# A pooled adjacency product with its gathered tiles transposed in another order

## The edit

B tile 0 is transposed before L tile 3 instead of after it, with four idle products ahead of each in place of fourteen ahead of L tile 3. B tile 1 is transposed after L tile 4 instead of after L tile 5. Half 0 of block 1 is run in three pieces of 5, 5 and 6 depth steps around L tiles 6 and 7, where it was two of 8 and 8, one before each. ScalarE's and VectorE's reads and the order of the banks follow.

```diff
             for rt in range(4):
+                if rt == 3:
+                    bk.plan("selB0_0", 4)
                 bk.plan(f"selL0_{rt}", 4)
-            bk.plan("selB0_0", 4)
             for c in range(2):
                 bk.plan(f"sel0_{c}_0", 1, [2 * c])
                 for rt in (4 + 2 * c, 5 + 2 * c):
                     bk.plan(f"selL0_{rt}", 4)
-                if c == 0:
-                    bk.plan("selB0_1", 4)
+                    if rt == 4:
+                        bk.plan("selB0_1", 4)
...
             for rt in range(4):
+                if rt == 3:
+                    sel_b0(0)
                 sel_l0(rt)
-            sel_b0(0)
             act.wait_ge(*at("pay_out", 0, 16))
-            for c in range(2):
-                for rt in (4 + 2 * c, 5 + 2 * c):
-                    sel_l0(rt)
-                if c == 0:
+            for rt in (4, 5, 6):
+                sel_l0(rt)
+                if rt == 4:
                     sel_b0(1)
-                sel0_out(c, [0])
+            sel0_out(0, [0])
+            sel_l0(7)
+            sel0_out(1, [0])
...
-            for rt in range(4):
+            for rt in range(8):
+                if rt == 3:
+                    sel_b0(0)
                 sel_l0_low(rt)
-            sel_b0(0)
-            for c in range(2):
-                for rt in (4 + 2 * c, 5 + 2 * c):
-                    sel_l0_low(rt)
-                if c == 0:
+                if rt == 4:
                     sel_b0(1)
...
                 if rt == 3:
-                    idle_product("selL0_3", 0, 14)
+                    idle_product("selB0_0", 0, 4)
+                    sel_b0(0)
+                    idle_product("selL0_3", 0, 4)
                 sel_l0(rt)
-            sel_b0(0)
             for rt in range(4):
                 for q in range(4):
                     bk.wait_read(pe, f"selL0_{rt}", q)
 
-            for c in range(2):
-                for i in range(2):
-                    sel_product(c, [0], (8 * i, 8 * i + 8))
-                    sel_l0(4 + 2 * c + i)
-                if c == 0:
-                    sel_b0(1)
+            sel_product(0, [0], (0, 8))
+            sel_l0(4)
+            sel_b0(1)
+            sel_product(0, [0], (8, 16))
+            sel_l0(5)
+            sel_product(1, [0], (0, 5))
+            sel_l0(6)
+            sel_product(1, [0], (5, 10))
+            sel_l0(7)
+            sel_product(1, [0], (10, 16))
             for rt in range(4, 8):
                 for q in range(4):
                     bk.wait_read(pe, f"selL0_{rt}", q)
```

## The program it belongs to

```python
def _augment(A):
    n = A.shape[0]
    I = jnp.eye(n, dtype=A.dtype)
    Aa = A + I
    return Aa @ Aa * (1.0 - I)

def _topk_pool(x, A, p):
    score = jnp.tanh(x @ p / jnp.linalg.norm(p))
    k = int(np.ceil(RATIO * x.shape[0]))
    vals, perm = jax.lax.top_k(score, k)
    xn = x[perm] * vals[:, None]
    An = A[perm][:, perm]
    return (xn, An, perm)

for i in range(1, DEPTH + 1):
    A2 = _augment(A)
    x, A, perm = _topk_pool(x, A2, pool_w[i - 1])
    x = _bn(jax.nn.relu(_gcn(x, A, conv_w[i], conv_b[i])), bn_g[i], bn_b[i])
```

## The kernel as it stood

| | us |
|---|---|
| time, median of 3 runs (lowest to highest) | 740.65 (738.33 to 741.41) |
| time of the profiled execution | 740.75 |
| span of the profiled execution | 739.0 |
| TensorE (PE) busy | 695.4 |
| VectorE (DVE) busy | 256.8 |
| ScalarE (ACT) busy | 215.4 |
| GpSimd (POOL) busy | 168.5 |
| PE share of the chain that ended last | 72% |

### Profiler output for the unedited kernel

How to read it: one execution, slowest core, us unless ns; L and a number is a source line. 1 busy time by engine, 2 the same in 40 slices (tenths; PEclk the granted TensorE clock), 3 DMA queues, 4 the chain that set the end, 5 groups by cost and what they waited for, 6 DMA issues and landing times.

```text
span 739.0 us, 9880 instructions
## 1 busy us (share of the span) xinstructions
PE 695.4 (94%) x3579; PEld 375.6 (51%) x3579; DVE 256.8 (35%) x689; ACT 215.4 (29%) x424; POOL 168.5 (23%) x156
## 2 busy tenths in 40 slices
PE   8999999999998999899999999987998889998998
PEld 4556554465544655444444446544554544444445
DVE  4766776043359633100000001160214135226601
ACT  3876633121117833101000002343023232112301
POOL 2999900000004417121100000013200370000000
PEclk9999999999999999999999997999999999999999
DMA  9556189999300862597445027829415595096601
GB/s 315 191 214 218 67 323 404 354 338 309 94 0 2 309 272 75 126 240 174 96 120 126 29 30 236 304 112 370 145 43 172 193 352 216 23 409 246 241 0 58
DMA packets 83910, 139.38 MB, mean 189 GB/s; under 512 B 37928, under 2 KB 63424, under 8 KB 80288
## 3 DMA queue, kind: packets, MB, share of 16 engines
q1 hardware_dynamic: 75936, 107.53, 43.8%
q0 software_dynamic: 7936, 31.34, 11.7%
HBM read 101.34 MB, written 48.00 MB: 202 GB/s over the span
## 4 chain that ended last, share of the span: by engine, by line
PE 72%; DVE 10%; DMA 7%; ACT 7%; issue 2%; POOL 1%; SPq 0%; DVEq 0%; ACTq 0%; POOLq 0%
PE ps L1872 22%; PE ps L1566 14%; PE ps L1523 7%; PE ps L1755 4%; PE ps L1951 4%; PE ps L1456 4%; PE ps L1519 3%; PE ps L1686 2%; PE ps L1704 2%; DMA a_rows<-big 2%; PE ps L1552 2%; ACT mid L921 1%; PE ps L1463 1%; DMA big<-adj_unit,perm 1%; DMA features<-big 1%
## 5 line engine op out<-in xcount | busy, mean ns | idle before, releaser
L1872 PE MATMUL ps<-big 128*128 (+1 forms) x768 | 166.7, 379 | 4.5 <-DVE big L1358 2.5
L1566 PE MATMUL ps<-big,mid 128*128 128x512 f16 (+1 forms) x576 | 127.1, 379 | 2.1 <-DVE mid L1082 1.7
L1872 PEld LDWEIGHTS ps<-big 128*128 (+1 forms) x768 | 74.9, 98 | 94.2 <-issue 5.0
L779 ACT ACTIVATE mid<-ps 128x512 f32<-128x512 f32 (+2 forms) x49 | 27.7, 590 | 236.7 <-PE ps L1872 139.5
L1566 PEld LDWEIGHTS ps<-big,mid 128*128 128x128 f16 (+1 forms) x576 | 56.0, 98 | 68.7 <-issue 4.6
L1099 DVE SCALAR_TENSOR_TENSOR big<-ps,big 128x512 f16<-128x512 f32 x64 | 41.9, 686 | 22.8 <-ACT big L815 22.4
L1463 PE MATMUL ps<-ident,ones 128*128 128x512 f16 x183 | 45.9, 393 | 3.5 <-POOL plus_s L632 2.5
L1523 PE MATMUL ps<-mid 128*128 128x512 f32 x96 | 49.1, 594 | 0.0
L1481 PE MATMUL ps<-big 128*128 128x512 f16 x192 | 47.6, 393 | 0.0
L662 POOL TENSOR_TENSOR mid<-mid 128x2048 f32<-128x2048 f32 x10 | 45.3, 4526 | 0.0
L1755 PE MATMUL ps<-mid,big 128*128 128x512 f32 (+1 forms) x84 | 41.8, 601 | 2.2 <-ACT big L888 1.4
(11 more groups left out here) (217 smaller groups left out, 804.6 us busy)
## 6 DMA issues: line engine op xcount, KB each, us to landing
big<-adjT_part SPq DMA_DIRECT2D x16, 2048.0 KB, 15.0
adjT_part<-big SPq DMA_DIRECT2D x8, 2048.0 KB, 21.8
mid<-in_adj SPq DMA_DIRECT2D x12, 1024.0 KB, 5.0
res<-in_adj SPq DMA_DIRECT2D x4, 1024.0 KB, 4.9
a1T_rows<-mid SPq DMA_DIRECT2D x8, 512.0 KB, 2.7
a_rows<-big SPq DMA_DIRECT2D x8, 512.0 KB, 2.7
x_nat<-in_x SPq DMA_DIRECT2D x4, 256.0 KB, 7.8
features<-mid SPq DMA_DIRECT2D x1, 1024.0 KB, 26.4
```

Of the source, the lines that this page charges most:

```text
L779: bk.read(nc.scalar.activation(dst, src, ACT.Copy, **kw), stage, i)
L1566: ins = T.matmul(ps[:, q, :], xx[:, k, :], atp[j][:, k, q * 512:(q + 1) * 512], start=start and n == 0, stop=stop and n == len(pairs) - 1, ...
L1872: ins = T.matmul(ps[:, bk.bank(f"sel0_{c}_{half}"), :], sel_b[c % 3][jb][:, k, :], sel_l[jl][:, k, half * 512:(half + 1) * 512], start=sta ...
```

## Expected

TensorE was taken to set the pace, its waits for PSUM results lying on the chain that ends last. Gains of 2.5 + 1.0 + 0.6 = 4.1 us, most reaching the end, gave 736.8 us, range 734.6 to 739.6.

## Timing with the edit

Change in run time: -0.63%.

The changed kernel took 735.47 us (median of 9 runs, 733.02 to 738.11), the kernel before on the same chip 740.52 us (9 runs, 738.32 to 742.46): ratio 0.9937, 95% interval 0.9919 to 0.9955, so 3.3 to 6.0 us faster.

The account below looks back on a forecast made before the run.

Parts of the forecast that it names:

- class of over 0.5%: Whole kernel time: faster by over 0.5%, chance 0.5, against within 0.5% at 0.45 and slower at 0.05.
- The wait behind the last tile, L tile 7: After L tile 7's transposes: TensorE's 2.5 us wait should vanish, covered by six steps of product, 18 matmuls, 4.0 us.
- The wait at B tile 1: After B tile 1's transposes: the 1.0 us wait for VectorE's copy vanishes, since half a product not reading it follows.
- The first start: Ahead of the first product: L tile 3's transposes begin near 261.9, the product near 266.4 instead of 266.99, gaining 0.6 us.
- go or shrink: Three TensorE waits on the chain, 2.5, 1.0 and 1.0 us, were to disappear or get shorter.
- Whether the gain lasts: Behind the changed stretch: TensorE is busy without a wait absorbing the gain, so most of 4.1 us should reach the end.
- The strongest way against it, a fallen clock: In the products: fewer idle products and a bare 2 us wait lower TensorE's clock, eating 4 us, giving about 743 us.

## Afterwards

### Why the prediction was right

The kernel became 0.63% faster (735.47 us against 740.52, ratio 0.9937, interval 0.9919 to 0.9955), inside the forecast of 736.8 us (734.6 to 739.6) and in the class of over 0.5% that had an even chance, though the interval reaches 0.45%. The forecast gain, 3.85 us (740.65 less 736.8), was 1.2 us short of the measured 5.05. The main cause is the one forecast: TensorE paced this stretch and stood idle three times while ScalarE and VectorE copied a transposed tile out of PSUM, for 0.98, 0.99 and 2.52 us; the change puts matmuls that do not read that tile behind the last two of these transposes, and takes one tile out of the chain ahead of the first product. The stretch from the fourteen idle products ahead of the first L tile to the end of the product went from 199.00 to 194.02 us in the profiles.

- **The wait behind the last tile, L tile 7 (2.5 us).** The forecast was that six depth steps of product, 4.0 us, would cover it. They did: with only half 0 of block 1 cut into pieces of 5, 5 and 6 depth steps, the last of them behind L tile 7, and nothing else moved, the wait was gone, the stretch fell by 2.74 us and the time by 0.48% (ratio 0.9952, 0.9936 to 0.9968). It is the largest part.
- **The wait at B tile 1 (1.0 us).** The forecast was that the second part of a half product that does not read it would cover it. With only this tile moved to stand behind L tile 4 the wait was gone and the stretch fell by 1.12 us. The forecast also had this tile wait some tenths for banks that L tile 4 still held; it waited 0.26 us, where it had waited 0.19 before.
- **Both moves gained 0.1 to 0.2 us more than the wait they removed.** Where TensorE goes on without a wait, the end of one group overlaps the start of the next: after the change a piece of product of 5.34 us that began at 264.79 us of the span was followed at 269.96, 0.17 us before it ended. A wait loses that overlap too. This is read from the rows and was not tried by itself.
- **The first start (0.6 us).** The forecast was that the first product would start earlier with B tile 0 transposed ahead of L tile 3. It did, but this term was too small: counted from the fourteen idle products that open the stretch, the changed kernel starts the first product after 17.83 us and the kernel before after 19.05, 1.22 us later; 0.99 of that is the shorter way from L tile 3's start to the product (4.48 us instead of 5.47) and 0.23 an earlier landing of the gather. With only this tile moved the stretch was 1.02 us shorter. What was mis-sized is the price of the turned tile, 2.32 us, which put L tile 3's start 0.4 us behind its gather. Those 2.32 us came from a place where the transposes waited for VectorE's copies to empty their banks; with four idle products ahead of the tile the next instructions began 1.78 us after it, and L tile 3 still started when its gather landed, 13.35 us into the stretch against 13.58 before and 13.45 to 13.67 in the other profiles. Without any of the eight idle products it started no earlier (13.51 us) and the time was that of the change (ratio to the kernel before 0.9938). The rest of the term held: VectorE emptied the tile 3.8 us after its start. The wait itself did not shrink, as the forecast's "go or shrink" has it: ahead of the first product it grew from 0.98 to 2.52 us, since B tile 0's work no longer fills a part of it.
- **Whether the gain lasts.** The sum was 4.1 us, and the time forecast left some of it out. By the median times nothing was lost: they differ by 5.05 us, the stretches by 4.98. Two profiles alone could not show it, since the eight profiled executions took between 289.46 and 293.18 us behind the product, where their code is the same.
- **The strongest way against it, a fallen clock.** The changed kernel waits 2.52 us ahead of its first product, but its granted clock stayed at 1.00 there. The forecast's price for this way does not add up: a fall that ate the 4 us would give about the time before, 740.7 us, and not 743. That the danger is real showed elsewhere: with only six idle products taken from the kernel before, its profile had about 3 us at half the clock after the wait of 2.54 us behind the last tile, and the product took 1.68 us longer.
- **Not the idle products.** The change drops six of them, some 1.3 us of TensorE time. Taking out six alone left the time the same (ratio 1.0001, 0.9985 to 1.0017): L tile 3 waited for its gather in their place (1.73 us instead of 0.56). Nor does it help that TensorE is merely busy: with eleven idle products in the wait behind L tile 7 the time was the same (0.9994, 0.9977 to 1.0012). In these runs only work that has to be done anyway paid.

The Trainium skill, in Perfetto Trace Analysis, under Optimizing Tensor Performance (Matmuls), advises rotating independent matmul groups through the banks so that the copies of one overlap the matmuls of the next. The trace agrees: the waits of 2.52 and 0.99 us vanished where an independent group followed, and a wait of 2.52 us stayed ahead of the first product, where none did.

### What to carry to other kernels

Where transposes are followed by work that reads their result, hold back some independent matmuls for the place behind the last transpose, as many as the copies take: 18 matmuls, 4.0 us, covered a tail of 2.5 us; fewer were not tried. Transposes whose data are there early belong ahead of the tile whose gather comes last, so that only that tile's own copies stand between the gather and the first product (4.48 us instead of 5.47). A duration taken from a place where the instructions were paced by something else (2.32 us) is not their cost when that pace is gone (1.78 us).

### What the runs showed of the hardware

The same wait of TensorE behind L tile 7, 2.52 to 2.54 us, was followed by a granted clock of 1.00 in three profiles and by some 3 us at 0.50 in a fourth, with the same instructions behind it. Ahead of the first product a wait of 2.52 to 2.55 us was followed by 1.00 in all three profiles that have it. What decided between them stays open.

A product that starts when VectorE has copied a turned tile began 0.24 us after that copy ended (0.24 or 0.25 in all profiles that have it), and one that starts when VectorE has emptied a first-factor tile (an L tile) 0.66 us after, before the change as after it (up to 0.70 in the other profiles). In the second case the code has four more waits on TensorE's queue behind the one that came last, all long satisfied. That these four cost the 0.42 us is an inference; no run took them away.
